# Router logits computed inside two earlier stages, a filled TensorE, and a first stage with its start, end and hand-driven tiles rearranged

## The edit

The logits of the first router are computed inside the first stage (`route_logits`, chunk by chunk, copied by ScalarE); those of the second router inside the norm ahead of it. Matmuls whose results are not used are placed ahead of the last parts of the first stage and at the start of that norm. The loads of the later weights are issued inside the first router's phase. The first chunk's programs are reordered, and some small operations go from GpSimd to VectorE. Tile 3 of each chunk is driven by VectorE.

```diff
-        HAND = (3, 6, 9, 12, 15, 18)
+        HAND = (6, 9, 12, 15, 18)
...
# start of the first stage, GpSimd
-            make_shift(1, 0)
             rest(0)
-            low_part(0, 0)
-            make_delta(0, 0)
-            make_u(0, 0)
-            make_shift(1, 1)
             rest(1)
...
# start, VectorE
+            excess_now(0, 0)
             ffn_add(0, 1)
             stats(1, 1)
-            scale(1, 1)
+            delta_now(0, 0)
             for i in range(TILES):
                 if i not in hand_no:
                     drive(i)
+                if i == 0:
+                    scale(1, 1)
+                    shift_now(1, 1)
                 scan(i)
...
# start, ScalarE
+            silu(0, 0, 0)
+            silu(0, 1, 4)
             copy_turned(0, 1)
-            silu(0, 0, 0)
             relu(0, 1)
             square(0, 1)
-            silu(0, 1, 4)
-            tanh(0, 1)
             take_low(0)
-            split_bc(0)
+            split_b(0)
             softplus_exp(0, 0)
             softplus_excess(0, 0)
+            tanh(0, 1)
+            take_c(0)
             softplus_ln(0, 0)
-            root(1, 1)
             act.wait_ge(neg_a_ready, 1)
             for i in range(AHEAD):
                 if i not in hand_no:
                     decays(i)
+            root(1, 1)
+            normalise(1, 1)
             skip_term(0)
-            normalise(1, 1)
...
# start, TensorE
-            turn_norm(0, 1)
-            ffn_k(0, 1)
             for k in range(2):
                 for part in range(2):
                     conv(0, 1, k, part, 4)
+            turn_norm(0, 1)
+            ffn_k(0, 1)
             pe.wait_ge(w_rest_in, 16 * len(g.rest_weights))
-            ffn_r(0, 1)
             project_low(0)
             project_bc(0)
             project_dt(0, 0)
+            ffn_r(0, 1)
+            project_dt(0, 1)
             ffn_v(0, 1)
-            project_dt(0, 1)
...
-            turn_norm(1, 1)
             for i in range(TILES):
...
+                if i == 1:
+                    turn_norm(1, 1)
...
+                if w >= 2 and t == 26:
+                    ...
+                    route_logits(w - 2)
...
# end of the first stage, TensorE
+            def keep_busy(count):
+                for _ in range(count):
+                    pe.transpose(bank[:, BANK_DRIVE, 0:P], ident[:, :], ident[:, :])
+
             p = CHUNKS - 1
+            pe.wait_ge(scanned, TILES)
+            keep_busy(4)
             turn_back(2 * p + 1, BANK_POST)
+            keep_busy(4)
             project_out(p)
+            pe.wait_ge(logits_copied, p - 1)
+            route_logits(p - 1)
+            keep_busy(16)
             turn_norm(2, p)
+            keep_busy(4)
             ffn_k(1, p)
+            keep_busy(4)
             ffn_r(1, p)
+            keep_busy(4)
             ffn_v(1, p)
+            keep_busy(24)
             turn_norm(3, p)
+            pe.wait_ge(logits_copied, p)
+            route_logits(p)
...
# norm ahead of the second router, TensorE
+            if keep_tokens:
+                for _ in range(28):
+                    pe.transpose(ps_logit[:, CH - P:CH], g.ident[:, :], g.ident[:, :])
             for c in range(CHUNKS):
...
                 last.then_inc(transposed, 1)
+                if keep_tokens and c > 0:
+                    route_logits(c - 1)
+            if keep_tokens:
+                route_logits(CHUNKS - 1)
...
# router
-            for t in range(NT):
-                lo = HALO + (t % TB) * P
-                last = pe.matmul(ps_logit[:, t * E:(t + 1) * E], g.xnT[:, t // TB, lo:lo + P], g.router[:, :],
-                                 start=True, stop=True)
-            last.then_inc(logits_ready, 1)
...
-        load_experts_phase(nc, g, A)
-        moe_route_phase(nc, g, "route0")
+        moe_route_phase(nc, g, "route0", A)
```

More of the change, by code:

```diff
@@ L95, in layernorm_phase @@
         transposed = s.sem("transposed")
+        if keep_tokens:
+            ps_logit = s.ps("ps_logit", [P, CH])
+            logits_ready = s.sem("logits_ready")
         psT_free = s.sem("psT_free")
@@ L164, in _ @@
                 last.then_inc(staged, 1)
+            if keep_tokens:
+                dve.wait_ge(logits_ready, 1)
+                dve.tensor_copy(g.logits[:, :, :].rearrange("p t e -> p (t e)"), ps_logit[:, 0:NT * E])
         @block.tensor
         def _(pe):
+            def route_logits(c):
+                pe.wait_ge(psT_free, SLOTS + c + 1)
+                for t in range(4 * c, 4 * c + 4):
+                    lo = HALO + (t % TB) * P
+                    last = pe.matmul(ps_logit[:, t * E:(t + 1) * E], g.xnT[:, t // TB, lo:lo + P], g.router[:, :],
+                                     start=True, stop=True)
+                if c == CHUNKS - 1:
+                    last.then_inc(logits_ready, 1)
+            if keep_tokens:
+                for _ in range(28):
+                    pe.transpose(ps_logit[:, CH - P:CH], g.ident[:, :], g.ident[:, :])
             for c in range(CHUNKS):
@@ L371, in macaron_phase @@
         rows_kept = s_.sem("rows_kept")
+        logits_ready = s_.sem("logits_ready")
+        logits_copied = s_.sem("logits_copied")
         block = s_.block()
@@ L480, in make_shift @@
                 pool.tensor_tensor(shift[k][:, :], mv[k][:, :, 0], rstd[k][:, :], ALU.mult).then_inc(shift_steps[k], 1)
-                pool.wait_ge(shift_steps[k], c + 1)
+                pool.wait_ge(shift_steps[k], c - 1 if k == 1 else c + 1)
                 pool.tensor_scalar(shift[k][:, :], shift[k][:, :], -1.0, None, ALU.mult).then_inc(norm_ready[k], 1)
@@ L570, in _ @@
                         make_shift(3, p)
-            make_shift(2, CHUNKS - 1)
-            make_shift(3, CHUNKS - 1)
         @block.scalar
@@ L604, in copy_turned, with copy_logits @@
                 act.activation(to, bank[:, BANK_POST if k > 1 else BANK_FFN, :], ACT.Copy).then_inc(norm_copied[k], 1)
+            def copy_logits(c):
+                act.wait_ge(logits_ready, c + 1)
+                act.activation(g.logits[:, 4 * c:4 * c + 4, :].rearrange("p t e -> p (t e)"), bank[:, 1, 0:4 * E],
+                               ACT.Copy).then_inc(logits_copied, 1)
             def relu(f, c):
@@ L652, in split_bc, with split_b @@
             def split_bc(m):
+                split_b(m)
+                take_c(m)
+            def split_b(m):
                 act.wait_ge(bc_summed, m + 1)
@@ L656, in split_bc, with take_c @@
                 act.activation(bc[:, m % 2, :], bank[0:2 * BC, 1, :], ACT.Copy).then_inc(bc_split, 1)
+            def take_c(m):
                 act.wait_ge(c_stored, 16 * m)
@@ L841, in _ @@
                     copy_back(2 * w, BANK_Z)
+                if w >= 2 and t == 28:
+                    copy_logits(w - 2)
                 if t == 29 and c + 1 < CHUNKS:
@@ L847, in _ @@
             root(2, p)
+            copy_logits(p - 1)
             normalise(2, p)
@@ L855, in _ @@
             copy_turned(3, p)
+            copy_logits(p)
         @block.vector
@@ L893, in scale, with delta_now, excess_now @@
                 dve.reciprocal(rstd[k][:, :], std[k][:, :]).then_inc(rstd_ready[k], 1)
+            def shift_now(k, c):
+                dve.wait_ge(rstd_ready[k], c + 1)
+                dve.scalar_tensor_tensor(out=shift[k][:, :], in0=mv[k][:, :, 0], scalar=-1.0, in1=rstd[k][:, :],
+                                         op0=ALU.mult, op1=ALU.mult).then_inc(norm_ready[k], 1)
+            def delta_now(m, blk):
+                k = 2 * m + blk
+                dve.wait_ge(ln_ready, k + 1)
+                dve.wait_ge(excess_added, k + 1)
+                dve.tensor_tensor(low_bits[:, blk, :], ln[:, blk, :], low_bits[:, blk, :], ALU.add)\
+                    .then_inc(ln_added, 1)
+                dve.wait_ge(ln_added, k + 1)
+                dve.wait_ge(ramp_ready, k + 1)
+                dve.tensor_tensor(delta[:, m % 2, blk, :], delta[:, m % 2, blk, :], low_bits[:, blk, :],
+                                  ALU.add).then_inc(delta_ready, 1)
+                dve.wait_ge(delta_ready, k + 1)
+                dve.tensor_tensor(u[:, m % 2, blk, :], delta[:, m % 2, blk, :], xc[:, m % 2, blk, :],
+                                  ALU.mult).then_inc(u_ready, 1)
+            def excess_now(m, blk):
+                k = 2 * m + blk
+                dve.wait_ge(excess_ready, k + 1)
+                dve.tensor_tensor(low_bits[:, blk, :], ex[:, blk, :], low_bits[:, blk, :], ALU.add)\
+                    .then_inc(excess_added, 1)
             def ffn_add(f, c):
@@ L984, in _ @@
             scale(1, 0)
+            shift_now(1, 0)
             dve.wait_ge(gate_exp, 2)
@@ L1042, in _ @@
             scale(2, p)
+            shift_now(2, p)
             ffn_add(1, p)
@@ L1045, in _ @@
             scale(3, p)
+            shift_now(3, p)
         @block.tensor
@@ L1088, in ffn_v, with route_logits @@
                 last.then_inc(v_ready[f], 1)
+            def route_logits(c):
```

(41 more changed lines are left out.)

## The computation

```python
x = x + 0.5 * _L0_ffn_ref(_layernorm(x), ...)      # token-shift feed-forward
x = x + _L0_attn_ref(_layernorm(x), ...)           # selective scan, 256 channels x 16 states
x = x + 0.5 * _L0_ffn_ref(_layernorm(x), ...)
x = x + 0.5 * _L1_ffn_ref(_layernorm(x), ...)      # router, best 2 of 8 experts (a)
x = x + _L1_attn_ref(_layernorm(x), ...)
x = x + 0.5 * _L1_ffn_ref(_layernorm(x), ...)      # router, best 2 of 8 experts (b)

def step(h, inp):                                  # the scan of _L0_attn_ref
    dlt_t, B_t, C_t, x_t = inp
    dA = jnp.exp(dlt_t[:, :, None] * A)
    h = h * dA + dlt_t[:, :, None] * B_t[:, None, :] * x_t[:, :, None]
    y_t = jnp.einsum('bdn,bn->bd', h, C_t)
    return (h, y_t)

# _L1_ffn_ref begins with
logits = jnp.einsum('tc,ec->te', x_flat, router_w)
probs = jax.nn.softmax(logits, axis=-1)
top_w, top_idx = jax.lax.top_k(probs, K)
```

## Baseline

| what | value |
|---|---|
| time, median of 3 runs | 2055.46 us (2055.42 to 2056.64) |
| the profiled execution: its time, its span | 2055.69 us, 2053.6 us |
| busy over the span: PE, DVE, ACT, POOL | 83%, 64%, 50%, 42% |
| busy from 280 to 350 us (inside the tiles): PE, DVE, ACT, POOL | 60.0, 59.4, 53.1, 55.0 of 70 us |
| granted TensorE clock: 280 to 350, 560 to 630, 720 to 734, 1760 to 1774 us | 0.90, 0.73, 0.50, 0.63 |
| matmuls of the logits, each router (L1421) | 64, about 0.215 us apart at a granted clock of 0.50 |

### Its profile

One profiled execution on the slowest core, in us unless ns is written; L12 is line 12 of the kernel. 1 busy time (PEld: TensorE's weight loads), 2 busy tenths in 40 slices (PEclk: granted clock), 3 DMA queues, 4 the chain that ended last, 5 costly groups with the idle time before them and its releaser, 6 DMA issues. The chain is left out here.

```text
span 2053.6 us, 39014 instructions
## 1 busy us (share of the span) xinstructions
PE 1711.2 (83%) x11082; PEld 1406.3 (68%) x11083; DVE 1313.5 (64%) x2894; ACT 1027.3 (50%) x2281; POOL 853.3 (42%) x929
## 2 busy tenths in 40 slices
PE   6689889989987548886299999999999999649883
PEld 4456656656645347775289889899988989648772
DVE  3588888888888463332656777677677767573334
ACT  4877777677674325553243433344343433235551
POOL 0687877877887227775100100010010000047772
PEclk9879889889876659998589999999999999759996
DMA  2335434434444121112200000000000000101115
GB/s 78 114 115 139 145 113 141 139 110 150 139 122 151 46 124 45 49 48 53 63 1 0 0 0 0 0 0 0 0 0 0 0 0 0 41 15 50 48 48 137
DMA packets 90064, 124.53 MB, mean 61 GB/s; under 512 B 12314, under 2 KB 45534, under 8 KB 89472
## 3 DMA queue, kind: packets, MB, share of 16 engines
q1 hardware_dynamic: 79904, 104.23, 16.9%
q0 software_dynamic: 9216, 17.85, 3.2%
q10 hardware_dynamic: 864, 1.51, 0.2%
HBM read 108.34 MB, written 16.25 MB: 61 GB/s over the span
## 5 line engine op out<-in xcount | busy, mean ns | idle before, releaser
L2009 ACT ACTIVATE attn_probs<-attn_ps_s,attn_neg_max 128x128 f32<-128x128 f32 (+7 forms) x258 | 190.7, 739 | 369.3 <-DVE attn_neg_max L2047 283.7
L511 POOL TENSOR_TENSOR taps_in<-mac_state,mac_c_all 128x512 f32<-128x512 f32 x256 | 326.1, 1275 | 71.5 <-DVE mac_state L941 61.4
L1932 PE MATMUL attn_ps_o<-attn_v,attn_pT 128*128 x2304 | 303.4, 277 | 1.9
L1932 PEld LDWEIGHTS attn_ps_o<-attn_v,attn_pT 128*128 128x128 f32 x2304 | 277.6, 192 | 7.5 <-issue 5.4
L1906 PE MATMUL attn_ps_s<-attn_xk,attn_y 128*128 (+1 forms) x1158 | 267.9, 358 | 1.1 <-ACT attn_probs L2009 1.1
L2047 DVE TENSOR_REDUCE attn_neg_max<-attn_ps_s 128x1 f32<-128x128 f32 (+7 forms) x258 | 194.1, 752 | 75.5 <-PE attn_ps_s L1908 74.1
L1856 POOL CAST attn_m<-attn_m_all 128x256 fp32r (+1 forms) x33 | 13.1, 400 | 546.4 <-PE attn_ps_p L1876 544.4
L1677 ACT ACTIVATE experts_hT<-experts_ps_h,experts_b 128x128 f32<-128x128 f32 x576 | 164.1, 368 | 103.4 <-PE experts_ps_h L1644 103.3
L1906 PEld LDWEIGHTS attn_ps_s<-attn_xk,attn_y 128*128 128x128 f32 x1158 | 195.5, 191 | 26.4 <-issue 1.3
L1150 PE MATMUL mac_bank<-ident,taps_in 128*128 128x128 f32 x1024 | 190.7, 325 | 14.9 <-POOL taps_in L511 14.9
L2084 DVE COPY attn_pT<-attn_ps_t 128x512 f32<-128x512 f32 (+3 forms) x384 | 198.3, 544 | 2.7
(11 more groups left out here) (253 smaller groups left out, 3051.2 us busy)
## 6 DMA issues: line engine op xcount, KB each, us to landing
mac_c_all<-c_rows SPq DMA_DIRECT2D x256, 256.0 KB, 3.3
mac_b_all<-c_rows SPq DMA_DIRECT2D x48, 256.0 KB, 3.6
combine_rows<-expert_rows SPq DMA_DIRECT2D x32, 256.0 KB, 4.9
w<-in_w SPq DMA_DIRECT2D x2, 2048.0 KB, 9.9
experts_xs<-token_rows,source POOLq DMA_INDIRECT x144, 2.5
expert_rows<-experts_ys,target POOLq DMA_INDIRECT x144, 2.3
x<-in_hidden SPq DMA_DIRECT2D x8, 256.0 KB, 5.7
token_rows<-mac_stage SPq DMA_DIRECT2D x8, 256.0 KB, 3.7
```

The costliest lines, as they stand in the source:

```text
L511: pool.tensor_tensor(read[:, i % READS, :], state[:, i % STATES, :], c_all[:, i % CSLOTS, :], ALU.mult)\
L1932: last = pe.matmul(ps_o[:, 0:D], pT[:, s % 2, j * P:(j + 1) * P], v[:, G % 2, j, (s // TB) * D:(s // TB + 1) * D], start=(j == 0), stop=(j ...
L2009: act.activation(probs[:, s % 2, 0:n], ps_s[:, s % 2, 0:n], ACT.Exp, bias=neg_max[:, s % 2:s % 2 + 1], accum_out=row_sum[:, s % 4:s % 4 + ...
```

## Timing with the edit

Run time went down by 0.55%.

| what | before | changed |
|---|---|---|
| time, median of 5 runs each | 2055.42 us (2054.43 to 2056.64) | 2044.49 us (2042.08 to 2044.97) |
| ratio | | 0.9945, 95% interval 0.9935 to 0.9956 |
| the profiled execution: its time, its span | 2055.69, 2053.6 us | 2043.49, 2041.7 us |

What follows compares the result with a forecast made beforehand. TensorE and barriers were taken to bound both routers, and VectorE, fed by in-order programs, the first stage's tiles. Terms: 13 + 3 + 4 + 2.5 + 2 - 2 = 22.5 us less, 2033 us, range 2025 to 2042 us.

Steps and rivals of the forecast that it cites:

- First router: First router: VectorE no longer waits 13.79 us for logits, one barrier goes, last chunk's logits add 1.8 us; about 13 us less.
- Filled TensorE at the end of the first stage: Ahead of the first stage's last parts, which ran at half clock: filling TensorE saves about 3 us.
- Second router: Second router: VectorE's 17.97 us wait shrinks by 11 us, the moved matmuls cost 7 us in the norm; 4 us less.
- strongest way to slower: Fill doesn't hold the clock, logits between tiles and tile 3 cost fully: some 6 us slower, 2062 us; slower chance 0.02.
- Start: First chunk: reorder frees the second drive, waiting until 68.79 us; first scan waits for a root; about 2.5 us less.
- Tile 3: First stage: fewer scan waits for GpSimd's drives against 8 x 0.70 us more on VectorE; about 2 us less.
- logits between the tiles: First stage, between tiles: the first router's logits hold up spreads; 2 us more.
- worst case: The strongest way to slower: tile 3 costs 5.4 us, logits between tiles 10 us; 2062 us; slower chance 0.02.

## Looking back

### Why the gain was real but half of what was forecast

The main cause of the gain is the first router. Its 64 logit matmuls ran at half clock for 13.79 us while VectorE had nothing to do. With the logits computed chunk by chunk in the first stage, and the load phase merged into the router's, the time from the first stage's last copy to VectorE's first operation fell from 20.71 to 6.95 us. With those logits alone put back the kernel took 2051.5 us instead of 2044.5 us, and that stretch 16.74 us. The merged phase's share shows there too: GpSimd's first operation of the router came 2.8 us behind the last copy, not 6.8 us as before, so merging gave 4.0 us and the logits the rest, 9.8 us. The other half of the forecast is missing because TensorE ran the second router's moved logits at half clock, so that they gained nothing (forecast: 4 us), and because the reordered start lost 2.8 us (forecast: a gain of 2.5 us). Term by term:

- **First router, forecast 13 us less: right.** It was 13.8 us less. The sum took the logits' 13.79 us less the 2.6 us of GpSimd's constants, which is 11.2 us, and gave back 1.8 us for the last chunk's logits; for the barrier and its issues, which have no price of their own, 3.6 us of the 13 us is left, and they measured 4.0 us. The forecast took the constants' time on GpSimd as the new start, and VectorE did start 0.03 us after them (720.00 + 0.29, then 720.32).
- **Filled TensorE at the end of the first stage, forecast 3 us less: the size was right, the cause only in part.** From the last scan to the last copy it took 27.97 us instead of 30.91 us. A faster TensorE gives 2.2 us of these 2.9 us, the output projection alone 1.4 us (3.43 to 2.05 us). The other 0.8 us come from another part of the change: VectorE makes the shift of the last chunk's two norms in one operation in place of two on GpSimd, and ScalarE goes on 0.41 us behind the reciprocal, not 0.79 us. No run leaves the unused matmuls out, so that they are why TensorE was faster is argued, not shown. The last transposes, 2.70 us after the fill of 24 had ended, ran slowly again (1.11 us).
- **Second router, forecast 4 us less: the step that failed first.** It said that the moved matmuls would run in the norm at full clock and cost 7 us there. They ran at half: each chunk's logits 1.72 us, a chunk every 2.45 us, and the stretch from the norm's start to VectorE's start in the router took 33.46 us instead of 33.10 us. With the logits put back it took 33.11 us; since the same norm took 33.05 to 33.47 us in other runs, nothing was gained, and the 0.4 us of loss is not shown. A fill nearly three times as long (76 transposes, not 28), so that the norm's matmuls began at full clock, gave only 1.6 to 2.0 us: 4.5 us behind the norm's first transpose the clock was at half again, with TensorE busy 13.68 of the next 14 us. A fill that doesn't hold the clock was the forecast's own strongest way to slower, priced at 4 us of loss; it came true, without that loss. The profile before already told it: the 64 logit matmuls were busy 13.79 of 14 us at a granted clock of 0.50, so a busy TensorE was no promise of the full clock. The Trainium skill ("TensorE: Matmul & The Clock Gate", Part 1) says that the default state is throttled and that activity releases the throttle. The trace agrees with the first half (0.50 behind 5.86 us without work), but by its records TensorE was busy 19.68 of 20 us here and was not released, where the same norm's transposes without the logits between them went from 0.50 to 0.91 before the change. Where the page and the measurement differ, the measurement decides.
- **Start, forecast 2.5 us less: the step that failed worst, by 5.3 us.** The changed kernel reached the first scan of chunk 1 2.8 us later, counted from VectorE's second statistics. The forecast named the root behind four decays, but counted the gain on the second drive, which the old order held up until 68.79 us. That drive was not on the path: with the root alone moved back the second scan came 4 us earlier than in the kernel before, and chunk 1 0.5 us later. What counts is when TensorE gets through chunk 1's convolution and the feed-forward behind it, because it runs them in program order between the tiles and the spreads wait behind them (tile 5's drive waited 3.56 us for TensorE, tile 13's 2.21 us). The root is in that chain: chunk 1's input is normalised, transposed, copied and split for the convolution. The split came 2.0 us later, and the feed-forward's matmuls ahead of tile 13 began 2.3 us later. With the root alone moved back the split came 1.9 us earlier than with the change, and chunk 1 2.3 us earlier. The other 0.5 us is TensorE's clock: two of these matmuls took 1.32 us before, 1.80 us in the changed kernel, and 1.80 us with the root moved back. The clock can do more: with the whole reorder undone chunk 1 also came 2.3 us earlier than with the change, but TensorE began the convolution's matmuls ahead of tile 13 only 0.65 us earlier, and passed them and the feed-forward's two at full clock (the two in 1.02 us).
- **Tile 3, forecast 2 us less, and logits between the tiles, forecast 2 us more: both near nothing.** From chunk 1's first scan to the last it took 537.26 us instead of 537.04 us; with tile 3 given back 537.36 us, with the logits taken out of the tiles 537.16 us. The 20.0 us of waits for GpSimd's drives were no measure of what tile 3 could give back: from chunk 1 on VectorE's scans waited 15.0 us for GpSimd with tile 3 given back to it, and 18.4 us without. The two errors cancelled each other, which was luck. (The forecast's worst case priced tile 3 at 5.4 us; its 8 drives of 0.70 us make 5.6 us.)

Between these two profiles the two steps that failed, 4.4 and 5.3 us, are 9.7 of the 11.6 us by which the forecast fell short.

### What to carry to other kernels

When work is moved into another stage, price it at the clock at which that very kind of instruction was seen to run, not at the clock that a busy engine ought to get: the row before, 13.79 us busy at 0.50, held the answer. When a chain's end is brought forward, follow the engine that runs in order past it: an early first scan is worth nothing if the next chunk's norm, pushed behind four other operations on ScalarE, is what TensorE waits for. And a sum of waits is no measure of what removing the waited-for work gives; here the waits mostly changed their name.

### What the runs showed of the hardware

- TensorE stayed at half clock (1.2 of 2.4 GHz) through 13.79 us of matmuls with 8 output columns on end, and through 20 us of transposes alternating with such matmuls, busy 19.68 us. Entered at full clock (1.00 from 1756 to 1761 us, TensorE busy 3.91 of 5 us), the same alternation was at 0.51 for the next 14 us, busy 13.68 us. Transposes without such matmuls between them began at 0.50 in the kernel before (1769 to 1773 us) and stood at 0.91 from 1773 to 1776 us. The short batch at the end of the first stage, 8 matmuls behind the output projection, ran in 0.96 us, at full clock.
- 28 transposes that nothing used ran at 0.116 us each at full clock, behind 1.33 us without work; 5.86 us after them the clock was at half. 76 of them ran at full clock for 8.49 us on end.
- The clock at which TensorE passes a few matmuls on the path moved the first stage by as much as an order of operations did: the same two matmuls of the feed-forward took 1.32 us in the kernel before and 1.80 us with the change, and with the same start of these matmuls chunk 1 came 0.5 us later where they took 1.80 us.
- The time at which the same instructions reach VectorE's second statistics varied from 20.35 to 23.41 us among kernels whose program up to there was the same or nearly so: 20.35 to 20.91 us in the four profiles from one chip, 23.31 and 23.41 us in the two from another, 22.47 and 22.62 us in those of the kernel before and the changed one. It goes with how fast TensorE passed chunk 0's feed-forward: each pair of its matmuls took 0.39 us in the four early profiles and 0.63 to 0.64 us in the others, and its last group 1.13 us, or 2.05 us in the two latest. A difference of 2 us in a first stage read from one profile of each kernel is therefore not a finding until it is counted from a common event.
- A table load of ScalarE took 1.28 us, and the operation behind it began at once (65.11, then 66.40). The Trainium skill ("ScalarE: Activation LUTs", "What ACT_TABLE_LOAD costs") gives about 1283 ns for the load, which the trace agrees with, and about 1380 ns of drain on top; no such gap shows here, neither ahead of the load (the decays ended at 65.09, the load began at 65.11) nor behind it.
